# A fixed order of operations, permuted on every engine of an attention and expert kernel

**Profile.** The page is one execution under the profiler, slowest core; times in us unless marked ns, Lnnn a source line. Parts: engine busy times, 40 slices in busy tenths (PEclk is TensorE's granted clock), DMA queues, the critical chain, the costliest instruction groups (busy, mean ns, idle before and its releaser), DMA issues. The chain is left out here.

```text
span 270.5 us, 6702 instructions; the slowest of 8 cores (269.1 to 270.5 us)
## 1 busy us (share of the span) xinstructions
PE 248.1 (92%) x2246; PEld 200.8 (74%) x2246; DVE 186.9 (69%) x494; ACT 201.3 (74%) x537; POOL 189.3 (70%) x200
## 2 busy tenths in 40 slices
...
GB/s 132 202 240 211 1 127 193 2 120 0 2 57 67 1 59 2 2 4 0 159 22 2 2 2 2 118 61 0 59 62 1 1 0 61 21 0 33 29 0 63
...
## 3 DMA queue, kind: packets, MB, share of 16 engines
...
...
## 5 line engine op out<-in xcount | busy, mean ns | idle before, releaser
L1075 PE MATMUL ring_ps<-w,h 128*128 128x256 f32 x192 | 45.3, 379 | 0.0
L2016 POOL TENSOR_TENSOR acc<-acc,tmp 128x256 f32<-128x256 f32 x48 | 35.0, 730 | 7.5 <-issue 1.8
L1075 PEld LDWEIGHTS ring_ps<-w,h 128*128 128x128 f32 x192 | 36.5, 190 | 5.1
L1956 POOL TENSOR_TENSOR prob<-prob,rden 128x784 f32<-128x784 f32 x16 | 27.7, 1739 | 6.4 <-DVE rden L1624 6.4
L1949 POOL TENSOR_TENSOR logit<-logit,lmax 128x784 f32<-128x784 f32 x16 | 25.3, 1587 | 9.2 <-DVE lmax L1615 9.2
L1861 POOL TENSOR_TENSOR z_r<-z_ss,minus_half 128x2 f32<-128x2 f32 (+1 forms) x25 | 17.4, 694 | 19.9 <-ACT z_sq_out L1386 19.8
L1386 ACT ACTIVATE z_sq_out<-ring_ps,root_eps 128x256 bf16<-128x256 f32 x48 | 22.3, 472 | 11.3 <-PE ring_ps L1075 10.4
L837 PE MATMUL ring_ps<-xn,wqkv 128*128 128x392 f32 (+2 forms) x80 | 27.5, 494 | 2.3 <-DVE xn L1594 2.3
L1827 DVE TENSOR_TENSOR z_s<-z_r,g_w 128x2 f32<-128x2 f32 x24 | 7.8, 326 | 29.2 <-POOL z_r L1861 23.0
L1329 ACT ACTIVATE h_sq_out<-ring_ps,root_eps 128x256 bf16<-128x256 f32 x48 | 22.6, 486 | 4.5 <-PE ring_ps L766 3.8
L1861 POOL TENSOR_TENSOR h_r<-h_ss,minus_half 128x2 f32<-128x2 f32 (+1 forms) x25 | 17.4, 697 | 9.2 <-ACT h_sq_out L1329 9.2
...
## 6 DMA issues: line engine op xcount, KB each, us to landing
...
```

What stands on the lines that cost most here:

```text
L1075: mm = pe.matmul(to[:, e * C:(e + 1) * C], h[:, row, tok], w2[:, row, :], start=False, stop=(e == 1 and c == CC - 1))
L1956: pool.tensor_tensor(prob[:, p % 2, :, 0:N], prob[:, p % 2, :, 0:N], rden[:, p % 2, :].unsqueeze(2).to_broadcast([P, HEADS, N]), ALU.mult) ...
L2016: pool.tensor_tensor(mine, mine, tmp[:, n % SLOTS, :], ALU.add).then_inc(combined.sem, 1)
```

**Starting point.**

| what | value |
| --- | --- |
| time, median of 3 runs | 273.34 us |
| profiled execution, its own time | 272.74 us |
| profiled execution, span of the slowest core | 270.5 us (cores 269.1 to 270.5) |
| granted TensorE clock, mean by core | 0.984 to 0.990 |
| PE (TensorE matmul) busy | 248.1 us, 92% |
| ACT (ScalarE) busy | 201.3 us, 74% |
| PEld (TensorE weight load) busy | 200.8 us, 74% |
| POOL (GpSimd) busy | 189.3 us, 70% |
| DVE (VectorE) busy | 186.9 us, 69% |
| HBM traffic | 13.9 MB, 52 GB/s over the span |

**Task.**

```python
def _L0_conv_ref(x, qkv_w, qkv_b, rpb, proj_w, proj_b):      # 16 heads of 16 features
    qkv = x.reshape(Bn, N, C) @ qkv_w.T + qkv_b
    q, k, v = (qkv[0] * scale, qkv[1], qkv[2])
    attn = softmax(q @ k.T + bias)                           # bias: rpb by relative position
    return (attn @ v) @ proj_w.T + proj_b

def _L1_attn_ref(x, wq, wk, wv, wo):                         # one head, causal
    scores = (x @ wq.T) @ (x @ wk.T).T / sqrt(D)
    return softmax(where(causal, scores, NEG_INF)) @ (x @ wv.T) @ wo.T

def _L1_ffn_ref(x, gate_W, gate_b, W1, b1, g1, be1, W2, b2, g2, be2):   # 4 experts, top 2
    topk_scores, topk_idx = top_k(x @ gate_W + gate_b, 2)
    h = relu(layernorm(x @ W1[e] + b1[e]) * g1[e] + be1[e])
    out[e] = layernorm(h @ W2[e] + b2[e]) * g2[e] + be2[e]
    return sum(softmax(topk_scores) * out[topk_idx]) + x

x = x + _L0_conv_ref(_gn(x), ...)          # _gn: group norm, 32 groups
t = t + _L1_attn_ref(_ln_t(t), ...)        # _ln_t: layer norm of a token
t = t + _L1_ffn_ref(_ln_t(t), ...)
```

**Modification.**

`SCHEDULE` holds the same entries in another order; nothing else is edited. The first entries (the loads of the first images, of `wqkv` and of `rpb`) stay where they are, and behind them operations of every engine move by a few places, some by more. Operations that move further near the start: `zero_v` (a memset on GpSimd of the buffer that takes v) from behind `add_rpb:0:1` to ahead of `gn_scale:0:1`; `load_w:0:5` and `load_w:0:6` (the second expert weights) from behind `load_xf:2:0` to ahead of `scores:0:0`; `gn_stat:1:0`, `gn_moments:1:0` and `gn_center:1:0` (the group norm of block 1) from the end of the score phase of block 0 into it; `qkv:1:0`, `qkv:1:1` from behind `turn_probs:0:5` to ahead of `turn_probs:0:4`. Near the end, `base:4:0` moves from behind `z_rstd:4:0` to ahead of `gather:3:1`, and `turn_h:4:0`, `turn_h:4:1` change places with `turn_g:4:0`. As the bank is taken from an operation's place in the list, some matmul groups also get another of the six banks. The diff, cut to the start and the end of the list:

```diff
--- before
+++ after
-load_xf:0:0 load_xf:0:1 load_w:0:0 load_w:0:1 load_w:0:7 zero_ffn:0:0 gn_square:0:0 gn_sums:0:0 load_w:0:2 masks:0:0
-zero_prob:0:0 group_mean:0:0 gn_stat:0:0 gn_square:0:1 gn_sums:0:1 zero_e2:0:0 gn_moments:0:0 gn_stat:0:1
-gn_moments:0:1 gn_rstd:0:0 gn_center:0:0 q_bias:0:0 gn_rstd:0:1 gn_scale:0:0 k_bias:0:0 qkv:0:0 gn_center:0:1 qkv:0:1
-v_bias:0:0 q_out:0:0 load_xf:1:0 qkv:0:2 load_xt:0:0 load_w:0:3 gn_scale:0:1 qkv:0:3 k_out:0:0 qkv:0:4 load_w:0:4
-q_out:0:1 k_out:0:1 qkv:0:5 q_out:0:2 qkv:0:6 q_out:0:3 gn_sums:1:0 gn_square:1:0 qkv:0:7 k_out:0:2 v_bias_out:0:0
-tail_masks:0:0 scores:0:0 proj_bias:0:0 k_out:0:3 residual_bias:0:0 v:0:0 add_rpb:0:0 row_max:0:0 scores:0:1 shift:0:0
-add_rpb:0:1 zero_v:0:0 exp:0:0 row_max:0:1 scores:0:2 y_product:0:0 sum_probs:0:0 shift:0:1 v_place:0:0 add_rpb:0:2
-v:0:1 scale_probs:0:0 row_max:0:2 exp:0:1 y_hi:0:0 sum_probs:0:1 shift:0:2 gn_stat:1:0 scores:0:3 y_lo:0:0
-turn_probs:0:0 scale_probs:0:1 add_rpb:0:3 turn_probs:0:1 probs_out:0:0 row_max:0:3 v_place:0:1 turn_probs:0:2
-gn_moments:1:0 turn_probs:0:3 probs_out:0:1 m_product:0:0 gn_center:1:0 exp:0:2 gn_rstd:1:0 probs_out:0:2 load_xf:2:0
-load_w:0:5 w1_center:0:0 attend:0:0 m_hi:0:0 probs_out:0:3 o_out:0:0 attend:0:1 shift:0:3 sum_probs:0:2 o_out:0:1
-project:0:0 load_w:0:6 exp:0:3 scale_probs:0:2 m_lo:0:0 project:0:1 sum_probs:0:3 turn_probs:0:4 gn_scale:1:0
-turn_probs:0:5 residual:0:0 scale_probs:0:3 qkv:1:0 gn_square:2:0 probs_out:0:4 residual:0:1 probs_out:0:5 w1_off:0:0
-turn_probs:0:6 turn_probs:0:7 probs_out:0:6 b1_center:0:0 qkv:1:1 probs_out:0:7 q_out:1:0 ln1_rstd:0:0 gn_sums:2:0
-ln1_rstd:0:1 attend:0:2 q_out:1:1 attend:0:3 o_out:0:2 qkv:1:2 o_out:0:3 ln1_shift:0:0 ln1_shift:0:1 w1_center:0:1
-gn_stat:2:0 qkv:1:3 k_out:1:0 gn_moments:2:0 project:0:2 b2_center:0:0 gn_rstd:2:0 project:0:3 k_out:1:1 v:1:0
...
-z_sq:3:1 store_out:2:0 h_out:3:4 z_rstd:3:1 gather:3:0 turn_h:3:5 h1_sq:4:0 turn_h:3:6 h_out:3:5 combine:3:1
-turn_h:3:7 z:3:2 h_out:3:6 gather:3:1 h_out:3:7 gate_weights:4:0 gate_exp:4:0 z:3:3 h1_rstd:4:0 h1_scale:4:0 z_sq:3:2
-be2_sum:3:1 z_rstd:3:2 z:3:4 z_sq:3:3 acc_start:3:1 combine:3:2 z_rstd:3:3 gather:3:2 z:3:5 z_sq:3:4 combine:3:3
-z_rstd:3:4 turn_g:4:0 gather:3:3 turn_h:4:0 turn_h:4:1 z_sq:3:5 z:4:0 combine:3:4 h_out:4:0 z_rstd:3:5 gather:3:4
-h_out:4:1 combine:3:5 g_out:4:0 gather:3:5 store_out:3:0 fold:4:0 z_sq:4:0 z_rstd:4:0 base:4:0 combine:4:0 finish:4:0
-store_out:4:0
+load_xf:0:0 load_xf:0:1 load_w:0:0 load_w:0:1 zero_ffn:0:0 gn_square:0:0 gn_sums:0:0 load_w:0:7 masks:0:0 load_w:0:2
+group_mean:0:0 zero_prob:0:0 gn_stat:0:0 gn_square:0:1 gn_sums:0:1 zero_e2:0:0 gn_moments:0:0 gn_stat:0:1
+gn_moments:0:1 gn_rstd:0:0 q_bias:0:0 gn_center:0:0 gn_rstd:0:1 gn_scale:0:0 k_bias:0:0 qkv:0:0 gn_center:0:1
+v_bias:0:0 qkv:0:1 load_xf:1:0 q_out:0:0 load_xt:0:0 zero_v:0:0 load_w:0:3 gn_scale:0:1 qkv:0:2 qkv:0:3 load_w:0:4
+k_out:0:0 gn_sums:1:0 qkv:0:4 q_out:0:1 k_out:0:1 qkv:0:5 q_out:0:2 qkv:0:6 q_out:0:3 load_w:0:5 gn_square:1:0 qkv:0:7
+k_out:0:2 v_bias_out:0:0 tail_masks:0:0 load_w:0:6 scores:0:0 k_out:0:3 proj_bias:0:0 residual_bias:0:0 gn_stat:1:0
+add_rpb:0:0 row_max:0:0 scores:0:1 shift:0:0 v:0:0 add_rpb:0:1 gn_moments:1:0 exp:0:0 row_max:0:1 scores:0:2
+sum_probs:0:0 y_product:0:0 shift:0:1 add_rpb:0:2 scale_probs:0:0 exp:0:1 v:0:1 row_max:0:2 y_hi:0:0 sum_probs:0:1
+v_place:0:0 shift:0:2 scores:0:3 gn_center:1:0 v_place:0:1 turn_probs:0:0 scale_probs:0:1 turn_probs:0:1 y_lo:0:0
+m_product:0:0 load_xf:2:0 probs_out:0:0 add_rpb:0:3 probs_out:0:1 gn_rstd:1:0 exp:0:2 w1_center:0:0 turn_probs:0:2
+m_hi:0:0 turn_probs:0:3 be2_hi:0:0 attend:0:0 row_max:0:3 probs_out:0:2 probs_out:0:3 m_lo:0:0 o_out:0:0 shift:0:3
+attend:0:1 sum_probs:0:2 project:0:0 o_out:0:1 project:0:1 gn_scale:1:0 exp:0:3 scale_probs:0:2 sum_probs:0:3
+gn_square:2:0 qkv:1:0 residual:0:0 scale_probs:0:3 qkv:1:1 q_out:1:0 residual:0:1 turn_probs:0:4 w1_off:0:0 q_out:1:1
+turn_probs:0:5 probs_out:0:4 turn_probs:0:6 w1_center:0:1 probs_out:0:5 turn_probs:0:7 probs_out:0:6 qkv:1:2
+probs_out:0:7 gn_sums:2:0 w1_off:0:1 attend:0:2 attend:0:3 o_out:0:2 qkv:1:3 b1_center:0:0 o_out:0:3 ln1_rstd:0:0
+k_out:1:0 ln1_rstd:0:1 b2_center:0:0 project:0:2 project:0:3 ln1_shift:0:0 k_out:1:1 residual:0:2 gn_stat:2:0 v:1:0
+ln1_shift:0:1 gn_moments:2:0 residual:0:3 ln1_norm:0:0 scores:1:0 ln1_norm:0:1 ln1_rstd:0:2 gn_center:2:0 turn_xn1:0:0
...
+h1:4:0 z_sq:3:1 h_out:3:4 z_rstd:3:1 store_out:2:0 turn_h:3:5 h1_sq:4:0 turn_h:3:6 gather:3:0 combine:3:1 h_out:3:5
+turn_h:3:7 z:3:2 h_out:3:6 gate_exp:4:0 h_out:3:7 h1_rstd:4:0 gate_weights:4:0 base:4:0 h1_scale:4:0 z:3:3 z_sq:3:2
+gather:3:1 be2_sum:3:1 z:3:4 z_rstd:3:2 z_sq:3:3 acc_start:3:1 combine:3:2 z_rstd:3:3 z:3:5 gather:3:2 z_sq:3:4
+combine:3:3 z_rstd:3:4 turn_h:4:0 turn_h:4:1 z_sq:3:5 turn_g:4:0 z:4:0 gather:3:3 combine:3:4 h_out:4:0 z_rstd:3:5
+h_out:4:1 gather:3:4 combine:3:5 g_out:4:0 gather:3:5 fold:4:0 z_sq:4:0 z_rstd:4:0 store_out:3:0 combine:4:0
+finish:4:0 store_out:4:0
```

More of the change, by code:

```diff
@@ L147 @@
-gn_stat:2:0 qkv:1:3 k_out:1:0 gn_moments:2:0 project:0:2 b2_center:0:0 gn_rstd:2:0 project:0:3 k_out:1:1 v:1:0
[L148 to L190, removed]
-probs_out:3:5 base:1:0 turn_probs:3:7 probs_out:3:6 turn_h:0:5 turn_h:0:6 probs_out:3:7 turn_xf:1:0 h_out:0:5
@@ L192 @@
-turn_h:0:7 turn_xf:1:1 h_out:0:6 project:3:0 exp1:2:0 project:3:1 xf_hi:1:0 xf_hi:1:1 xf_lo:1:0 z:0:0 residual:3:0
-residual:3:1 ln1_rstd:3:0 z:0:1 z_sq:0:0 xf_lo:1:1 h_out:0:7 z_rstd:0:0 combine:0:0 attend:3:2 z_sq:0:1 attend:3:3
-turn_p1:2:0 ln1_shift:3:0 o_out:3:2 z_rstd:0:1 z:0:2 o_out:3:3 ln1_norm:3:0 gather:0:0 combine:0:1 project:3:2
-gather:0:1 z_sq:0:2 project:3:3 p1_out:2:0 h1:1:0 z_rstd:0:2 ln1_rstd:3:1 combine:0:2 be2_sum:0:1 attend1:2:0
-h1_sq:1:0 ln1_shift:3:1 residual:3:2 attend1:2:1 ln1_norm:3:1 h1_rstd:1:0 residual:3:3 z:0:3 ln1_rstd:3:2 h1_scale:1:0
@@ L197 @@
-sum1:2:0 ln1_rstd:3:3 acc_start:0:1 turn_xn1:3:0 ln1_shift:3:2 t2:2:0 gather:0:2 turn_xn1:3:1 z:0:4 xn1_out:3:0 t2:2:1
-z_sq:0:3 ln1_shift:3:3 store_t2:2:0 ln1_norm:3:2 z_rstd:0:3 ln1_norm:3:3 h1:1:1 combine:0:3 z_sq:0:4 xn1_lo:3:0
-xn1_out:3:1 turn_xn1:3:2 z_rstd:0:4 turn_xn1:3:3 z:0:5 xn1_out:3:2 xn1_lo:3:1 gather:0:3 xn1_out:3:3 xn1_lo:3:2
-h1_sq:1:1 xn1_lo:3:3 load_t2:2:0 combine:0:4 u:3:0 h1_rstd:1:1 z_sq:0:5 gather:0:4 h1:1:2 h1_scale:1:1 u_out:3:0
-z_rstd:0:5 u:3:1 combine:0:5 h1:1:3 gather:0:5 u_out:3:1 ln2_stats:2:0 h1_sq:1:2 h1:1:4 store_out:0:0 h1_sq:1:3
@@ L202 @@
-h1_rstd:1:2 ln2_rstd:2:0 score1:3:0 h1_sq:1:4 h1_rstd:1:3 h1_scale:1:2 gate:1:0 mask1:3:0 h1_scale:1:3 ln2_shift:2:0
-v1:3:0 shift1:3:0 ln2_norm:2:0 h1_rstd:1:4 h1:1:5 exp1:3:0 base:2:0 h1_scale:1:4 sum1:3:0 turn_p1:3:0 gate_copy:1:0
-h1_sq:1:5 v1:3:1 gate_weights:1:0 v1_out:3:0 h1_rstd:1:5 p1_out:3:0 turn_h:1:0 v1_out:3:1 turn_h:1:1 gate_exp:1:0
-h1_scale:1:5 attend1:3:0 h_out:1:0 turn_h:1:2 turn_h:1:3 h_out:1:1 t2:3:0 turn_h:1:4 h_out:1:2 turn_h:1:5 turn_g:1:0
-h_out:1:3 attend1:3:1 h_out:1:4 turn_h:1:6 h_out:1:5 t2:3:1 turn_xf:2:0 turn_xf:2:1 xf_hi:2:0 z:1:0 store_t2:3:0
@@ L207 @@
-xf_hi:2:1 xf_lo:2:0 g_out:1:0 xf_lo:2:1 h_out:1:6 turn_h:1:7 z_sq:1:0 be2_sum:1:0 be2_sum:1:1 h1:2:0 h_out:1:7
-z_rstd:1:0 h1:2:1 combine:1:0 load_t2:3:0 h1_sq:2:0 acc_start:1:0 h1_rstd:2:0 z:1:1 acc_start:1:1 h1_sq:2:1 gather:1:0
-h1_scale:2:0 z:1:2 h1_rstd:2:1 z_sq:1:1 ln2_stats:3:0 z:1:3 z_sq:1:2 ln2_rstd:3:0 h1_scale:2:1 z_rstd:1:1
-ln2_shift:3:0 ln2_norm:3:0 z_rstd:1:2 h1:2:2 combine:1:1 gather:1:1 h1:2:3 combine:1:2 h1_sq:2:2 gather:1:2 z_sq:1:3
-h1:2:4 h1_sq:2:3 z_rstd:1:3 gate:2:0 h1_rstd:2:2 combine:1:3 h1_sq:2:4 h1_rstd:2:3 h1_scale:2:2 turn_xf:3:0
@@ L212 @@
-gate_copy:2:0 h1_rstd:2:4 h1:2:5 h1_scale:2:3 gather:1:3 h1_scale:2:4 turn_xf:3:1 turn_h:2:0 xf_hi:3:0 turn_h:2:1
-xf_hi:3:1 xf_lo:3:0 z:1:4 h1_sq:2:5 xf_lo:3:1 gate_weights:2:0 gate_exp:2:0 h1_rstd:2:5 gate:3:0 h1_scale:2:5 z_sq:1:4
-turn_h:2:2 gate_copy:3:0 z:1:5 h_out:2:0 z_rstd:1:4 h_out:2:1 combine:1:4 h_out:2:2 gather:1:4 turn_h:2:3 h1:3:0
-h_out:2:3 z_sq:1:5 turn_g:2:0 z:2:0 h1_sq:3:0 z_rstd:1:5 g_out:2:0 combine:1:5 h1_rstd:3:0 gather:1:5 h1_scale:3:0
-turn_h:2:4 turn_h:2:5 z_sq:2:0 h1:3:1 store_out:1:0 h_out:2:4 z_rstd:2:0 h1:3:2 h_out:2:5 combine:2:0 gate_exp:3:0
@@ L217 @@
-h1_sq:3:1 be2_sum:2:0 h1:3:3 h1_sq:3:2 h1_rstd:3:1 acc_start:2:0 gate_weights:3:0 h1_scale:3:1 h1_rstd:3:2 turn_h:2:6
-turn_h:2:7 h_out:2:6 base:3:0 z:2:1 h1_scale:3:2 h1_sq:3:3 load_t2:4:0 z:2:2 z_sq:2:1 h1_rstd:3:3 gather:2:0
-h1_scale:3:3 h_out:2:7 turn_h:3:0 turn_h:3:1 z_rstd:2:1 z_sq:2:2 h1:3:4 combine:2:1 z_rstd:2:2 z:2:3 ln2_stats:4:0
-gather:2:1 h1_sq:3:4 combine:2:2 h_out:3:0 ln2_rstd:4:0 h_out:3:1 be2_sum:2:1 turn_h:3:2 h1_rstd:3:4 z_sq:2:3
-acc_start:2:1 turn_h:3:3 ln2_shift:4:0 h1:3:5 h1_scale:3:4 z_rstd:2:3 h_out:3:2 gather:2:2 z:2:4 h_out:3:3 combine:2:3
@@ L222 @@
-ln2_norm:4:0 gather:2:3 h1_sq:3:5 turn_g:3:0 turn_xf:4:0 z_sq:2:4 turn_xf:4:1 z:2:5 h1_rstd:3:5 xf_hi:4:0 z_rstd:2:4
```

(49 more changed lines are left out.)

31 lines of the change are left out of this document (added).

**Forecast.** The prediction took TensorE to bound the kernel, close to full from 40 to 260 us. Some 2.5 us back from the first softmax, end moves zero: 273.3 - 2.5 = 270.8 us, range 266.5 to 275.0 us.

**Effect.** Change in run time: -2.3%.

The kernel with the new order took 266.77 us (median of 4 runs), the kernel before 273.26 us beside it. The ratio is 0.9769, with a 95% interval of 0.9747 to 0.979, so it is 2.3% faster, some 6.3 us by the ratio. Where an execution fell into a slower state (287.83 and 289.88 us here), the medians count it in and the ratios leave it out; the two medians differ by 6.5 us.

What follows compares the result with a forecast made beforehand.

Steps and rivals of the forecast that it cites:

- the softmax of the first block gives back about 2.5 us: Between 20 and 40 us, TensorE idles 3.5 us awaiting the first block's softmax; some 2.5 us expected back.
- the 3.5 us from which the 2.5 were taken: TensorE's idle time ahead of 40 us: 1.17 us between 20 and 30 us, 2.34 us between 30 and 40.
- between 40 and 260 us only idle fractions could be won: From 40 to 260 us TensorE is close to full; the change can only remove or add idle fractions of a microsecond.
- idle time is all there is to win while TensorE is busy: From 40 to 260 us: every matmul is kept, so only idle fractions of a microsecond can go.
- the memset of 1.81 us amid the first softmax: GpSimd's v-buffer memset at 24.17 us moves to an unoccupied stretch; one of two moves behind the 2.5 us.
- the q, k, v product of block 1 fills the gap ahead of the probability transposes: Earlier group norm readies this product, which waited 0.65 us, to fill the transposes' 0.85 us wait for GpSimd.
- the moves at the end: End of the list: they shift work of under a microsecond and count as zero.
- The way to the slower side: Setup arithmetic on full VectorE, 55 to 70 us, delays scores or layer norm: about 279 us; slower by over 2%: 0.11.
- the six microseconds that the prediction set for it: The slower side's cost: TensorE held up about a microsecond for each of some six pairs of images.

**Why the prediction was right in direction and too small.**

The main cause of the 6.3 us: in the old order TensorE came, at several places up to about 180 us, to a matmul whose input was not yet there, with ready matmuls behind it; in the new order it finds its input ready, because the engines' orders fit each other. Up to the end of the second expert product, TensorE's idle time fell by 4.2 us of the 5.3 us by which the two traces then differ (medians of eight cores: 15.63 to 11.39 us idle). With the first 200 of the list's 986 entries alone in the new order (up to 60 us) the kernel gained 2.6 us, with the first 673 (up to 170 us) it gained 5.7, with all of them 6.3, each by its ratio to the kernel before.

Point by point:

- **That TensorE bounds the kernel and that the softmax of the first block gives back about 2.5 us** was right in the sum. The new order up to 60 us, alone, took 270.35 us against 272.93: 2.6 us. The split was in part luck. Of the 1.17 us of idle TensorE between 20 and 30 us nothing came back (it is 1.44 us after, a wait for k in place of one for the bias); 1.7 us came back between 30 and 40 us; and the 0.65 us wait for the q, k, v product lies behind 40 us, outside the 3.5 us from which the 2.5 were taken.
- **That between 40 and 260 us only idle fractions could be won, and so nothing worth counting**, was the step that failed. It was read off two full stretches, 55 to 70 and 200 to 220 us. The four stretches between 40 and 100 us, of which the prediction used one, held 2.69 us of idle TensorE in all, with 1.35 us of it between 85 and 100 us; with the new order 0.25 us was left between 40 and 100 us. With the new order kept up to 170 us, 3.1 us more were gained than with it up to 60 us (5.7 against 2.6). This is the term that was mis-sized: 0 forecast, some 3 us measured.
- **That idle time is all there is to win while TensorE is busy** was wrong too. Of 5.3 us at the end of the second expert product, 1.1 us is busy time (5.3 less 4.2 us of idle), for the same matmuls. The Trainium skill's page "Perfetto Trace Analysis", section "Tensor Engine Instruction (MATMUL, LD_WEIGHTS)", says that the profiler estimates a matmul's end and does not observe it. The trace agrees so far that busy time is no fixed amount of work: it differs between two traces of the same matmuls. Back to back, two halves of the probability transposes took 1.71 us in the trace after; apart, in the trace before, they took 0.97 and 0.95. What makes up the rest of the 1.1 us is not shown.
- **That the memset of 1.81 us amid the first softmax was one of the two causes** was wrong. With the memset alone moved away the kernel took 273.58 us against 273.71, no difference. GpSimd had been nearly full there, 9.61 of 10 us, but with the memset gone TensorE still waited 1.17 us for VectorE's bias addition and 1.04 us for the scaled probabilities. One wait for GpSimd did shrink, from 0.80 to 0.15 us; TensorE's idle time up to 60 us stayed as it was, 13.03 us.
- **That the q, k, v product of block 1 fills the gap ahead of the probability transposes** was right. In the trace after, its first two chunks run from 37.23 to 40.10 us and the transposes follow with no idle time. But TensorE's new order does not stand alone; this one move was not tried by itself. With TensorE's order changed up to 60 us and the other engines left, the kernel took 282.05 us, 9.1 us slower; with the others changed and TensorE left it took 284.52 us, 11.6 us slower.
- **That the moves at the end are worth zero** was off by 0.7 us. From the last full expert product to the last matmul the kernel before took 8.9 us, the one after 8.2. A part of it is a collision: in the kernel before, GpSimd's last addition, 0.72 us, stood beside VectorE's multiplication of 128 numbers, which took 0.61 us; with the addition moved forward the multiplication took 0.16 us.
- **The way to the slower side**, setup arithmetic on a full VectorE holding up TensorE, did not come about: VectorE was as full as before between 55 and 70 us, 14.61 against 14.70 of 15 us, and TensorE gained there. The two kernels in which the engines' orders disagreed show a form of it, VectorE and TensorE holding each other up, and at 9.1 and 11.6 us it was more costly than the six microseconds that the prediction set for it.
- **The range**, 266.5 to 275.0 us, held the 266.77 us, at its very edge, and the outcome of over 2% had been given 0.17.

What stays open: which of the moves between 60 and 180 us are needed for the 3 us there. The longest wait between 85 and 100 us in the kernel before, 0.62 us at 92.94 us, is a wait of the scores for VectorE's bias addition, and VectorE's list was changed at many places ahead of it. They were not tried one by one. That the engines need each other's new order was shown for the first 60 us alone.
